# Cross-attention and expert feed-forward on one core: padding, contiguous back products, shares applied in the expert tiles

## The chip, the cores and the metric

The kernel runs on one core of one Trainium2 chip. Its time is device microseconds of one launch. Engines: TensorE (PE) multiplies matrices, VectorE (DVE) and ScalarE (ACT) do elementwise work, GpSimd (POOL) does small work and issues indirect DMAs, SyncE (SP) issues the other DMAs. PE's clock is granted by a throttle; a granted clock of 1.00 in the profile is 2.4 GHz, 0.50 is 1.2 GHz.

## The reference

There are 32 sequences of 128 tokens of 128 floats. Twice a residual is added: first cross-attention on a context, then a transformer layer whose feed-forward part goes to two of eight experts per token. Cut to what matters here:

```python
x = x + xattn(layernorm(x), ctx, mask, ...)          # block A
src = layernorm(x)
# block B, on src:
qkv = src @ in_proj_w.T + in_proj_b                  # q, k: the "back products" of block A
...                                                  # attention over the 32 sequences, out projection
x1 = ln(src + attn_out, ln1_g, ln1_b)
tok = x1.reshape(-1, d)
probs = softmax(tok @ gate_w.T + gate_b)
topv, topi = top_k(probs, 2)
topv = topv / sum(topv)                              # the two shares of a token
for e in range(E):
    h = relu(tok @ w1[e].T + b1[e]) @ w2[e].T + b2[e]
    moe_out = moe_out + combine[:, e:e + 1] * h      # combine holds the shares
out = x + ln(x1 + moe_out, ln2_g, ln2_b)
```

## The kernel before, in words

Every engine has one instruction queue, written by hand; semaphores order the engines. There are two blocks.

**Block A** (to 220.5 us of the profile) works on 8 groups of 4 sequences in a pipeline that is written out per engine: in iteration g the scores and softmax of group g, the projections of group g+1, the rest of the attention of group g-1 (`turn_rec`, `broadcast_rec`, `out_proj`), the transposes of group g-2 (`turn_src`), and the back products of group g-3 (`back_q` L826, `back_k` L832), which compute q and k of block B. `evac_src` (ACT, L344) writes the transposed rows of a group, src, into `src_all`, laid out dimension by token by sequence, so that one sequence's tokens lie 32 floats apart. The back products read it so, 512 columns at a time. They, the transposes and the broadcast share one PSUM bank, `r0`; only the very last products have other banks (`rear_bank`). The row sums of the softmax come from a tree of additions on POOL, and DVE reduces its last step (L501). DVE computes the layernorm's `shift` (L537) one iteration later. SP also writes six big fills of the region of sorted rows (L267) and the experts' weight tables (L259 to L263) between its loads.

**Block B** handles 8 chunks of 512 tokens: attention over the 32 sequences, layernorm, gate, the two picks of each token, their ranks, and a destination row for each. `scatter` on POOL (L1578) writes the rows (row, index) to `sorted_rows`, one region for each expert. Rows that nobody writes keep the fill, whose index lies outside and is dropped. DVE then computes a table (L1431 to L1445) of expert and first row for each tile.

The expert loop has 23 tiles of 512 rows. SP loads the weights (`load_weights`, L1118 and L1122) and the rows (`load_rows`, L1111). PE transposes the rows (L1795), multiplies with the first weights (L1807 to L1809), ACT applies relu (L1255), PE multiplies with the second weights (`expert_out`, L1818), DVE adds b2 (`add_b2`, L1489), and POOL scatters the results to `expert_rows`, four indirect DMAs a tile (L1597). A tile's `add_b2` waits until the scatters two tiles earlier have landed.

The output stage goes over the 8 chunks: SP loads both rows of each token (`load_y`, L1128), DVE weighs them with the shares and adds x1 (`weigh`, L1517 and L1522, four operations each), statistics (L1526 to L1531), POOL's rstd (L1606), DVE's shift and scale (L1535, L1540), ACT's normalization (L1263), POOL's last addition (L1613), SP's stores (L1133). SP sends the load for chunk c+5 behind the stores of chunk c.

## Time and profile before

| | us |
|---|---|
| median of 3 runs | 715.54 (713.71 to 717.22) |
| the profiled execution | 720.77 |
| its span | 719.0 |
| PE busy | 526.6 (73%) |
| DVE, ACT, POOL busy | 270.6, 270.4, 263.4 |
| block A, to | 220.5 |
| chunks of block B, to | about 467 |
| expert loop | 488.6 to 657 |
| output stage, to | 719.0 |

Rows of the timeline give the start and the length of an operation in us, engine, line, operation, output and inputs, the shape, and in brackets how long the engine was idle before and what released it. A tile's name is that of the memory that it lies in, so `src_all<-q_all` in the output stage is no tile of block A. "x4" are four instructions in a row that are shown as one.

### The profile page before, as it was taken

What the parts mean: (1) busy time and instruction counts of PE and PEld (TensorE: products, weight loads), DVE (VectorE), ACT (ScalarE), POOL (GpSimd) and SP (SyncE); (2) the same over time, 40 slices, a digit from 0 to 9 for tenths busy, and PEclk for the clock granted to TensorE, in tenths of its full rate; (3) what the DMA queues carried; (4) which work ended last, traced back from release to release, by engine and by line L of the source; (5) the groups of instructions that cost most, each with busy time, mean ns of one, the idle gap of its engine ahead of it and who ended that gap; (6) DMA issues with size and microseconds to landing.
All of it is one profiled execution on the core that took longest, in us unless ns stands there. A gap on an engine that the chain in (4) does not pass through costs nothing.

```text
span 719.0 us, 15987 instructions
## 1 busy us (share of the span) xinstructions
PE 526.6 (73%) x6397; PEld 406.7 (57%) x6397; DVE 270.6 (38%) x1010; ACT 270.4 (38%) x494; POOL 263.4 (37%) x272
## 2 busy tenths in 40 slices
PE   3779979999757887878778785407999999994000
PEld 2656745665524666657555564306988998983000
DVE  5755746543214252324232232521112221132893
ACT  1415544665443554233253321003343544341131
POOL 3335514534200004040422404440545555556253
PEclk9859878999655796567575665557999999998555
DMA  7803698555011001111111010153567667650452
GB/s 222 236 27 113 244 377 295 212 211 211 31 58 31 3 12 46 39 32 31 33 42 50 29 35 31 56 168 121 158 175 217 191 194 227 190 191 3 152 140 58
DMA packets 67933, 87.92 MB, mean 122 GB/s; under 512 B 9133, under 2 KB 40568, under 8 KB 67860
## 3 DMA queue, kind: packets, MB, share of 16 engines
q1 hardware_dynamic: 61380, 77.93, 34.0%
q0 software_dynamic: 4992, 8.54, 3.6%
q8 instruction: 51, 0.84, 0.5%
q10 hardware_dynamic: 1488, 0.43, 0.2%
q14 instruction: 22, 0.18, 0.1%
HBM read 44.18 MB, written 42.94 MB: 121 GB/s over the span
## 4 chain that ended last, share of the span: by engine, by line
PE 41%; issue 11%; ACT 4%; POOL 4%; DVE 3%; DMA 3%; SPq 1%; another core or an unknown queue 1%; POOLq 0%; ACTq 0%; DVEq 0%
PE bank L1818 10%; PE bank L1654 5%; PE bank_s L1637 5%; PE bank_s L1676 3%; PE bank L1694 2%; PE bank L1737 2%; PE bank L1717 2%; PE bank L1809 1%; PE bank L1701 1%; PE bank_s L1807 1%; PE bank_s L1809 1%; ACT k_bd L1169 1%; PE bank_s L1808 1%; DMA expert_rows<-ex,k_bd 1%; PE bank_s L1669 1%
## 5 line engine op out<-in xcount | busy, mean ns | idle before, releaser
L1597 POOL DMA_INDIRECT expert_rows<-ex,k_bd x92 | 90.9, 988 | 95.2 <-DVE ex L1489 72.7
L1818 PE MATMUL bank<-k_bd,k_all 128*128 128x128 f32 x736 | 86.6, 276 | 1.8 <-ACT k_all L1255 1.2
L1818 PEld LDWEIGHTS bank<-k_bd,k_all 128*128 128x128 f32 x736 | 84.0, 192 | 3.4 <-DVE ex L1489 2.4
L1578 POOL DMA_INDIRECT sorted_rows<-x_row,dest x64 | 62.3, 973 | 33.5 <-issue 17.6
L1255 ACT ACTIVATE k_all<-bank_s,k_bd 128x512 f32<-128x512 f32 x46 | 30.0, 685 | 91.0 <-PE bank L1809 45.1
L1567 POOL TENSOR_TENSOR rstd<-var,neg_half 128x4 f32<-128x4 f32 x8 | 8.3, 1032 | 151.7 <-DVE var L1357 151.7
L1176 ACT ACTIVATE v_bd<-bank 128x512 f32<-128x512 f32 x32 | 19.0, 594 | 95.7 <-PE bank L1654 87.1
L1654 PE MATMUL bank<-wv_m,src_all 128*32 128x128 f32 x1024 | 46.7, 339 | 9.7 <-ACT v_bd L1176 6.4
L1322 DVE TENSOR_REDUCE neg_max<-bank_s 128x16 f32<-128x512 f32 x32 | 20.6, 686 | 83.0 <-PE bank_s L1637 83.0
L1654 PEld LDWEIGHTS bank<-wv_m,src_all 128*32 128x32 f32 x1024 | 34.8, 137 | 18.9 <-ACT v_bd L1176 10.3
L1482 DVE TENSOR_TENSOR x_lo<-bank_s,x_hi 128x512 fp32r<-128x512 f32 x23 | 15.9, 692 | 77.8 <-ACT x_hi L1247 41.7
L1489 DVE TENSOR_TENSOR ex<-bank,k_bd 128x512 f32<-128x512 f32 x23 | 15.9, 692 | 71.9 <-remote 50.0
L1637 PE MATMUL bank_s<-k_bd,q_all 32*32 32x128 f32 x1024 | 35.7, 349 | 8.7 <-issue 7.9
L1676 PE MATMUL bank_s<-ident,ex 128*128 128x128 f32 x128 | 28.4, 396 | 12.0 <-issue 10.6
L646 POOL TENSOR_TENSOR tree<-ex_a 128x512 f32<-128x512 f32 x16 | 20.3, 1271 | 42.5 <-ACT ex_a L322 42.5
L1637 PEld LDWEIGHTS bank_s<-k_bd,q_all 32*32 32x32 f32 x1024 | 22.0, 131 | 21.4 <-issue 21.4
L1676 PEld LDWEIGHTS bank_s<-ident,ex 128*128 128x128 f32 x128 | 23.6, 209 | 16.6 <-issue 12.7
L1795 PE MATMUL bank_s<-ident,k_bd 128*128 128x128 f32 x92 | 14.4, 280 | 24.0 <-DMA k_bd<-sorted_rows 24.0
L328 ACT ACTIVATE pt_a<-bank_s 128x512 f32<-128x512 f32 x32 | 18.8, 597 | 31.7 <-PE bank_s L771 31.5
L1255 ACT ACTIVATE k_all<-bank,k_bd 128x512 f32<-128x512 f32 x46 | 29.8, 690 | 0.3 <-PE bank L1809 0.3
L493 DVE TENSOR_REDUCE neg_max<-bank_s 128x4 f32<-128x512 f32 x32 | 19.9, 683 | 25.7 <-PE bank_s L743 25.7
L1263 ACT ACTIVATE src_all<-src_all,shift,rstd 128x128 f32<-128x128 f32 x32 | 13.2, 482 | 43.1 <-DVE shift L1535 43.1
(219 smaller groups left out, 1136.7 us busy)
## 6 DMA issues: line engine op xcount, KB each, us to landing
sorted_rows<-fill SPq DMA_DIRECT2D x6, 3168.0 KB, 12.5
wr<-wtab_r SPq DMA_DIRECT2D x23, 512.0 KB
k_bd<-wtab_f SPq DMA_DIRECT2D x23, 322.0 KB
k_bd<-sorted_rows SPq DMA_DIRECT2D x23, 264.0 KB
residuals<-x SPq DMA_DIRECT2D x8, 512.0 KB, 3.1
q_all<-expert_rows SPq DMA_DIRECT2D x8, 512.0 KB, 3.7
x_t<-in_x SPq DMA_DIRECT2D x8, 256.0 KB, 6.1
c_t<-in_ctx SPq DMA_DIRECT2D x8, 256.0 KB, 4.6
```

What stands on the lines that cost most here:

```text
L328: nc.scalar.activation(pt[:, b, :], ps_s[:, b, :], ACT.Copy).then_inc(pt_sb, 1)
L493: nc.vector.tensor_reduce(neg_max[:, b * NH:(b + 1) * NH], ps_s[:, b, :].rearrange("p (h s) -> p h s", h=NH), AX_X, ALU.max, negate=True). ...
L646: nc.gpsimd.tensor_tensor(rows[:, :, :], probs[:, :, 0:64], probs[:, :, 64:128], ALU.add).then_inc(tree_sb, 1)
L1176: nc.scalar.activation(v_bd[:, c % 2, q * 4:q * 4 + 4, :, 0:32], v_ps[:, :].rearrange("p (t g n) -> p t g n", t=4, g=4), ACT.Copy).then_in ...
L1255: nc.scalar.activation(hid[:, j % 2, f, :], h_ps[f], ACT.Relu, bias=wf[:, j % WB, FC * P + f:FC * P + f + 1]).then_inc(h_sb, 1)
L1322: nc.vector.tensor_reduce(neg_max[:, u % 2, i * 16:(i + 1) * 16], ps_s[:, 2 * (u % 2) + i, :].rearrange("p (r s) -> p r s", s=S), AX_X, AL ...
L1578: nc.gpsimd.indirect_dma_start(xs[:, :], bass.IndirectOffsetOnAxis(dest[:, c, k, q:q + 1], 0), x_row[:, k, c * NQ + q, :], None).then_inc( ...
L1597: nc.gpsimd.indirect_dma_start(y_all[:, :], bass.IndirectOffsetOnAxis(xt[:, j % XB, q, D:D + 1].bitcast(U32), 0), y_sb[:, j % 2, q, :], No ...
L1637: mm = nc.tensor.matmul(ps_s[j * S:(j + 1) * S, g, q * P:(q + 1) * P], q_all[rows, c * CT + t, :], k_bd[rows, c % 2, t, :, :], start=(q == ...
L1654: mm = nc.tensor.matmul(v_ps[h * S:(h + 1) * S, i * P:(i + 1) * P], src_all[:, c * CT + q * 4 + i, :], wv_m[:, h, :], start=True, stop=True)
L1676: mm = nc.tensor.transpose(ps_s[:, g, q * P:(q + 1) * P], ex[:, g, q * P:(q + 1) * P], ident[:, :])
L1818: mm = nc.tensor.matmul(bank[:, q * D:(q + 1) * D], hid[:, j % 2, f, q * P:(q + 1) * P], wf[:, j % WB, f * P:(f + 1) * P], start=(f == 0 a ...
```

## The change

Four things are changed.

1. The six fills in block A and their set-up on POOL are gone. In block B one write pads a common place behind the regions, and eight writes on SP (`pad`) put 512 rows of fill behind each expert's rows. Their addresses are read from `starts`, a copy of the counts. `load_rows` waits for them (`filled`). Each region is larger by 512 rows, and the table has one link more, which bounds the rows.
2. `evac_src` writes the transposed rows contiguously (`src_t`, in the memory of `proj_rows`), the back products read that, and a copy on ACT (`keep_src`) writes `src_all` for block B.
3. At the end of block A the broadcast, `back_q` and `back_k` of the last groups use idle banks (`f0`, `f1`), the last group's row sums are four reductions on DVE (POOL's tree is left out for it), the last shifts come right behind their moments, and PE's and ACT's orders change.
4. The shares are worked out per chunk (`gap_exp` on ACT, `shares` on DVE) and travel in column D+1 of the rows. In the expert tiles, behind `add_b2`, `share_of` multiplies each 128 rows with their share and adds the token's row; half the usual denominator and four times the epsilon allow for the token's row being added twice. A scatter waits for its own 128 rows only. The output stage adds the two rows in one operation.

```diff
             def evac_src(g):
                 act.wait_ge(rear_ps, 3 * g + 1)
-                nc.scalar.activation(ts_of(src_all, g), r0[:, :].rearrange("p (s t) -> p s t", s=GB), ACT.Copy).then_inc(rear_sb, 1)
+                nc.scalar.activation(src_t[:, :], r0[:, :], ACT.Copy).then_inc(rear_sb, 1)
+
+            def keep_src(g):
+                act.wait_ge(rear_sb, 3 * g + 1)
+                nc.scalar.activation(ts_of(src_all, g), src_t[:, :].rearrange("p (s t) -> p s t", s=GB), ACT.Copy)
...
-                if g < 6:
-                    sp.dma_start(xs_blk[g * (XS_BLOCKS // 6):(g + 1) * (XS_BLOCKS // 6)].rearrange("n p x -> p n x"),
-                                 fill[:, :, :].rearrange("p q c -> p (q c)").unsqueeze(1).to_broadcast(
-                                     [P, XS_BLOCKS // 6, 4 * RW])).then_inc(filled, 16)
...
             def back_q(g):
                 pe.wait_ge(rear_sb, 3 * g + 1)
-                nc.tensor.matmul(rear_bank(g, f0)[:, :], proj_t[:, 0, :], ts_of(src_all, g), start=True, stop=True
+                if g == NG - 2:
+                    pe.wait_ge(enct_sb, NG)
+                nc.tensor.matmul(back_q_bank(g)[:, :], proj_t[:, 0, :], src_t[:, :], start=True, stop=True
                                  ).then_inc(rear_ps, 1)
...
+                else:
+                    for b in range(GB):
+                        dve.wait_ge(exp_sb, 4 * g + b + 1)
+                        ins = nc.vector.tensor_reduce(row_sum[:, b * NH:(b + 1) * NH],
+                                                      ex[:, b, :].rearrange("p (h s) -> p h s", h=NH), AX_X, ALU.add)
+                    ins.then_inc(recs_sb, 1)
...
+            def pad(e):
+                r = sp.value_load(starts[0:1, e:e + 1], min_val=0, max_val=E * REGION - TS)
+                sp.dma_start(xs[bass.ds(r, TS), :].rearrange("(p q) c -> p (q c)", q=SQ),
+                             fill[:, 0:SQ, :].rearrange("p q c -> p (q c)")).then_inc(filled, 16)
+
+            sp.wait_ge(fill_rdy, 3)
+            for e in range(E):
+                pad(e)
+            sp.wait_ge(table, 2 + TABLE)
             for j in range(WB):
                 load_weights(j)
+            sp.wait_ge(filled, 16 * E + 16)
             sp.wait_ge(scattered, 16 * 2 * NQ * NC)
...
+            def shares(c):
+                dve.wait_ge(gap_sb, c + 1)
...
+                nc.vector.tensor_scalar(half_den[:, :], gaps[:, c, :], 0.5, 0.5, ALU.mult, ALU.add).then_inc(wt_sb, 1)
+                dve.wait_ge(wt_sb, 3 * c + 1)
+                nc.vector.reciprocal(first, half_den[:, :]).then_inc(wt_sb, 1)
+                dve.wait_ge(wt_sb, 3 * c + 2)
+                nc.vector.tensor_tensor(x_row[:, 1, c * NQ:(c + 1) * NQ, D + 1], first, gaps[:, c, :], ALU.mult
+                                        ).then_inc(wt_sb, 1)
...
+            def share_of(j):
+                dve.wait_ge(yb_sb, j + 1)
+                for q in range(SQ):
+                    row = xt[:, j % XB, q, :]
+                    nc.vector.scalar_tensor_tensor(y_sb[:, j % 2, q, :], y_sb[:, j % 2, q, :], row[:, D + 1:D + 2],
+                                                   row[:, 0:D], ALU.mult, ALU.add).then_inc(ysb_rdy, 1)
...
+                nc.vector.tensor_tensor(z[:, c % 4, :, :], yk[:, c % YB, 0, :, :], yk[:, c % YB, 1, :, :], ALU.add
+                                        ).then_inc(z_sb, 1)
...
             def scatter(j):
-                pool.wait_ge(ysb_rdy, j + 1)
                 for q in range(SQ):
+                    pool.wait_ge(ysb_rdy, SQ * j + q + 1)
```

What this moves on PE at the end of block A. Before, from the last group's attention on (L785 is `attend`, L826 and L832 the back products, L753 `turn_rec`, L800 `broadcast_rec`, L809 `out_proj`, L821 `turn_src`):

```order
L785 MATMUL bank<-pt_a,v_tok 32x128 x16
L826 MATMUL bank<-src_all,proj_t 128x512
L753 MATMUL bank<-ident,row_rec 16x128
L800 MATMUL bank<-rec_t,spread 128x128 x4
L809 MATMUL bank<-wo_x,enc_t 128x128 x4
L832 MATMUL bank<-src_all,proj_t 128x512
L821 MATMUL bank<-ident,x 128x128 x4
```

The same place of the change (L842 and L849 are the back products, L765 `turn_rec`, L814 `broadcast_rec`, L823 `out_proj`, L835 `turn_src`):

```order
L797 MATMUL bank<-pt_a,v_tok 32x128 x16
L765 MATMUL bank<-ident,row_rec 16x128
L842 MATMUL bank<-proj_rows,proj_t 128x512
L849 MATMUL bank<-proj_rows,proj_t 128x512
L814 MATMUL bank<-rec_t,spread 128x128 x4
L823 MATMUL bank<-wo_x,enc_t 128x128 x4
L835 MATMUL bank<-ident,x 128x128 x4
```

The second back product of group 5 stood behind the last group's output projection and stands ahead of its broadcast; what follows (the last two groups' transposes and products) keeps its order.

On SP between the chunks and the experts, before (L1095 copies rows, L1115 reads the table, L1118 and L1122 load weights):

```order
L1095 DMA x_row<-x_row 128x4x128 x2
L1115 TENSOR_LOAD tab
L1115 ISA x2
L1118 ISA
L1118 DMA wr<-wtab_r 128x1024
L1122 ISA
L1122 DMA k_bd<-wtab_f 128x644
```

and in the change (L1157 and L1158 are one pad, which stands eight times in a row; L1133, L1136 and L1140 load weights):

```order
L1110 DMA x_row<-x_row 128x4x128 x2
L1157 TENSOR_LOAD starts
L1157 ISA x2
L1158 ISA
L1158 DMA sorted_rows<-fill 128x528
...
L1133 TENSOR_LOAD tab
L1133 ISA x2
L1136 ISA
L1136 DMA wr<-wtab_r 128x1024
L1140 ISA
L1140 DMA k_bd<-wtab_f 128x644
```

The first weights stand behind eight pads, 32 rows of the queue.

On DVE in the expert loop, before (L1482 is the low half of the transposed rows, L1489 `add_b2`):

```order
L1499 TENSOR_TENSOR wt<-wt,gaps 128x32
L1482 TENSOR_TENSOR x_lo<-bank_s,x_hi 128x512 x2
L1489 TENSOR_TENSOR ex<-bank,k_bd 128x512
L1482 TENSOR_TENSOR x_lo<-bank_s,x_hi 128x512
L1489 TENSOR_TENSOR ex<-bank,k_bd 128x512
```

and in the change (L1542 is `share_of`):

```order
L1490 TENSOR_SCALAR tab<-seen 128x23
L1527 TENSOR_TENSOR x_lo<-bank_s,x_hi 128x512 x2
L1534 TENSOR_TENSOR ex<-bank,k_bd 128x512
L1542 SCALAR_TENSOR_TENSOR ex<-ex,k_bd 128x128 x4
L1527 TENSOR_TENSOR x_lo<-bank_s,x_hi 128x512
L1534 TENSOR_TENSOR ex<-bank,k_bd 128x512
```

Four operations come in behind each `add_b2`, ahead of the next tile's low half, and the shares' three operations ahead of the loop are gone.

## Rows read from the trace of the kernel before

**Rows 1.** Stages: us, PE, PEld, DVE, ACT, POOL, clock, DMA share, GB/s

```profile
177.00:220.50 43.50, 29.62 (x111) 16.22 (x111) 7.40 (x27) 19.00 (x32) 6.91 (x8) 0.58 0.11 37
220.50:433.50 213.00, 172.85 (x3409) 129.06 (x3409) 73.38 (x326) 82.92 (x153) 47.49 (x52) 0.69 0.11 32
488.60:657.00 168.40, 160.77 (x1104) 144.80 (x1104) 34.73 (x51) 69.55 (x115) 86.66 (x88) 0.98 0.56 171
657.00:719.00 62.00, 0.00 (x0) 0.00 (x0) 40.29 (x155) 13.18 (x32) 25.40 (x20) 0.51 0.37 102
```

**Rows 2.** Timeline, PE, one running iteration: start, us, operation, [idle, releaser]

```profile
142.14 1.96 PE L832 MATMUL bank<-src_all,proj_t 128*128 128x512 f32 x2
...
145.43 1.12 PE L800 MATMUL bank<-rec_t,spread 16*128 16x128 f32 x8 [0.31 <-ACT k_all L355]
```

**Rows 3.** Timeline, PE, the output projection in a running iteration and in the tail

```profile
147.39 1.16 PE L809 MATMUL bank<-wo_x,enc_t 128*128 128x128 f32 x8 [0.26 <-DVE enc_t L510]
...
196.50 2.08 PE L809 MATMUL bank<-wo_x,enc_t 128*128 128x128 f32 x8 [0.84 <-DVE enc_t L510]
```

**Rows 4.** Timeline, DVE, block A, the wait for an input tile

```profile
104.04 0.29 DVE L442 BATCH_NORM_STATS2 stats<-x_t 128x6 f32<-128x128 f32 x1 [9.00 <-DMA x_t<-in_x]
```

**Rows 5.** Timeline, ACT, PE and DVE, end of block A

```profile
200.32 1.11 ACT L355 ACTIVATE k_all<-bank,vec 128x512 f32<-128x512 f32 x1 [6.49 <-PE bank L832]
...
205.13 2.07 PE L826 MATMUL bank<-src_all,proj_t 128*128 128x512 f32 x2 [1.11 <-ACT src_all L344]
...
213.10 1.12 PE L821 MATMUL bank<-ident,x 128*128 128x128 f32 x4 [2.62 <-ACT x L339]
...
219.15 1.07 DVE L542 TENSOR_SCALAR k_all<-bank,vec 128x512 f32<-128x512 f32 x1 [14.96 <-PE bank L832]
```

**Rows 6.** Timeline, DVE, POOL, SP's queue and PE, between chunks and experts

```profile
470.91 0.18 DVE L1445 SCALAR_TENSOR_TENSOR tab<-iota_f,seen 128x23 int32<-128x23 f32 x1 [0.34 <-DVE tab L1444]
...
476.67 0.96 POOL L1578 DMA_INDIRECT sorted_rows<-x_row,dest  x1 [0.30 <-issue]
...
483.01 3.64 SPq L1111 DMA_DIRECT2D k_bd<-sorted_rows  x4
...
488.60 0.69 PE L1795 MATMUL bank_s<-ident,k_bd 128*128 128x128 f32 x2 [22.28 <-DMA k_bd<-sorted_rows]
```

**Rows 7.** Timeline, DVE and POOL, expert loop

```profile
521.77 0.69 DVE L1489 TENSOR_TENSOR ex<-bank,k_bd 128x512 f32<-128x512 f32 x1 [3.63 <-remote]
...
523.23 0.98 POOL L1597 DMA_INDIRECT expert_rows<-ex,k_bd  x1 [2.49 <-DVE ex L1489]
...
644.49 1.89 DVE L1506 TENSOR_TENSOR v_bd<-v_bd,be 128x512 f32<-128x512 f32 x3
...
645.34 1.28 POOL L1597 DMA_INDIRECT expert_rows<-ex,k_bd  x1 [2.43 <-DVE ex L1489]
```

**Rows 8.** Timeline, DVE, POOL and SP's queue, output stage

```profile
668.38 1.14 DVE L1517 SCALAR_TENSOR_TENSOR src_all<-q_all,wt,x_row 128x128 f32<-128x128 f32 x4 [9.43 <-DMA q_all<-expert_rows]
...
672.79 1.13 DVE L1522 SCALAR_TENSOR_TENSOR src_all<-q_all,wt,src_all 128x128 f32<-128x128 f32 x4
...
681.48 1.80 SPq L1133 DMA_DIRECT2D out_x<-src_all  x4
...
683.74 1.46 POOL L1606 TENSOR_TENSOR rstd<-var,neg_half 128x4 f32<-128x4 f32 x1 [2.28 <-DVE var L1531]
...
684.24 1.13 DVE L1517 SCALAR_TENSOR_TENSOR src_all<-q_all,wt,x_row 128x128 f32<-128x128 f32 x4
...
685.18 1.32 POOL L1613 TENSOR_TENSOR src_all<-src_all,v_bd 128x512 f32<-128x512 f32 x1
...
685.29 2.14 DVE L1522 SCALAR_TENSOR_TENSOR src_all<-q_all,wt,src_all 128x128 f32<-128x128 f32 x4
...
688.68 0.68 DVE L1540 TENSOR_TENSOR src_all<-src_all,g 128x512 f32<-128x512 f32 x1
...
703.65 0.17 DVE L1531 TENSOR_SCALAR var<-mv 128x4 f32<-128x4 f32 x1
```

More of the change, by code:

```diff
@@ L90, in build @@
         tab = sb("tab", [P, 2, NT], I32)
+        starts = sb("starts", [P, E], I32)
+        fill = sb("fill", [P, 4, RW])
         with ExitStack() as heads:
@@ L386, in _ @@
                     weights_hi(8, r0)
+                if g == NG:
+                    evac_rec(g - 1)
                 if back:
                     evac_bq(g - 3)
-                if mid:
+                if head and mid:
                     evac_rec(g - 1)
@@ L423, in _ @@
                     evac_v(g + 1)
+                if turn:
+                    keep_src(g - 2)
                 if g == 1:
@@ L578, in _ @@
             stats_in(2)
-            for g in range(NG + 2):
+            for g in range(NG + 1):
                 head, front, mid = g < NG, g + 1 < NG, 1 <= g <= NG
@@ L612, in _ @@
                     moments(g - 1)
+                if g >= NG - 1:
+                    shifts(g - 1)
             last_back_k()
@@ L887, in _ @@
                     weights(8, r0)
-                if mid:
+                if head and mid:
                     turn_rec(g - 1)
@@ L918, in _ @@
                     weights(10, r0)
-                if head and mid:
+                if mid:
                     broadcast_rec(g - 1)
@@ L922, in _ @@
                     turn_probs(g, 0)
-                if head and mid:
+                if mid:
                     out_proj(g - 1)
@@ L1223, in _ @@
                     tokens(k - 2)
+                if odd and 2 <= k < NC + 2:
+                    gap_exp(k - 2)
                 head = u < UNITS
@@ L1239, in _ @@
                     exps(u, 1)
-            act.wait_ge(route, 5 * NC)
-            nc.scalar.activation(gaps[:, :, :], gaps[:, :, :], ACT.Exp).then_inc(table, 1)
             def tokens_hi(j):
@@ L1461, in _ @@
                         destinations(k - 2)
+                        shares(k - 2)
                     if 1 <= k <= NC:
@@ L1541, in scaled @@
                                         g2[:, :].unsqueeze(1).to_broadcast([P, NQ, D]), ALU.mult).then_inc(om_sb, 1)
-            dve.wait_ge(table, 3 + TABLE)
-            shares()
+            dve.wait_ge(table, 2 + TABLE)
             tokens_lo(0)
```

137 lines of the change are left out of this document (65 added, 72 removed).

## The prediction

> **What bounds the kernel now.** I read the busy table by stage first, then the timeline of PE in each stage, and last, wherever an instruction stood idle before it started, who released it. The reader is to see that each stage has a different limit. In the closing steps of block A [rows 1] (first line) PE is busy 29.6 of 43.5 us at a granted clock of 0.58, about half of full speed. In the expert loop [rows 1] (third line) PE is busy 160.8 of 168.4 us at 0.98, so little is free there. In the output stage [rows 1] (last line) PE does nothing and DVE is busy 40.3 of 62.0 us. One core runs one program, so what is saved in one stage is kept by the next unless a shared thing (a DMA queue, a port of SBUF) is late there. The profiled execution took 720.77 us, which is its span of 719.0 us and 1.77 us around it; it lies 5.23 us over the median of 715.54 us. I work out a difference in the profiled execution and take it off the median. A measurement of this kernel can tell about 0.5% (3.6 us) from no change.
>
> **Block A, contiguous source.** In the running iterations a group has two back products, each 512 columns read with a stride of 32 out of `src_all`, two passes each: 1.96 us [rows 2] (first line). Four products of 128 columns that are read contiguously (also 512 columns in two passes) took 1.16 us with the clock up [rows 3] (first line) and 2.08 us with the clock down [rows 3] (second line). So a product saves 0.8 us at full clock, and nothing at half clock, where a strided one in the tail takes 2.07 [rows 5] (second line). PE is the bound of a running iteration: the second product is followed within 0.31 us by the next matmuls that waited for its eviction [rows 2] (second line). I take 2 x 0.8 = 1.6 us for each of the three groups whose products stand in full iterations at full clock (the fourth product pair falls into the iteration in which DVE stood still for 9.0 us for an input tile [rows 4] and is hidden). That is -4.8 us. Bounds: 0 if the stride is not what costs, and -8 if the fourth pair counts too and the eviction's wait shrinks with it. The added copy on ACT (`keep_src`, strided out, 128x512, nearest row the strided eviction at 1.1 us [rows 5] (first line)) lies beside PE's projections of a later group, and nobody waits for `src_all` before block B; uncovered it would cost 1.1 us per group.
>
> **Block A, no fills.** The six fills sit on SP's queue; one of them stands between the input loads ahead of the 9.0 us wait [rows 4]. Five other table writes stand there too and stay. I take -1 us, from 0 to -2.3.
>
> **Block A, the end.** Before, the last three groups pass one after the other through one bank: transposes, eviction, product, eviction, product, eviction. ACT stands idle 6.49 us for a product, PE 2.62 us for the last group's normalized rows, and DVE's last eviction ends at 220.2 us after standing 14.96 us; from the start of the last transposes (213.1) to that end pass 7.1 us [rows 5]. The change puts the products of group 5 ahead of the last group's broadcast, in other banks, and has the shifts computed right behind the moments, so that the evictions of one group lie beside the products of another. I walked through the new order with the durations of these rows. The last group's shares come some 2.4 us later than now, since four reductions of 512 columns stand where one of 256 stood, and two products (4.1 us) stand ahead of its broadcast; but its rows are then normalized as soon as their shift is there, ahead of the second eviction of group 6, not behind it. The last transposes come near 209.3, and 7.1 us later the stage ends, near 216.4 instead of 220.2. I take -3.7 us (bounds -2 and -6). Block A together: -9.5 us.
>
> **Block B, chunks.** Per chunk an exp of 128x4 on ACT and three DVE operations of 128x4 (about 0.2 us each) are added; of these 213 us DVE is busy 73 and ACT 83, PE 173 [rows 1] (second line), so PE's work hides them until the last chunk, where the last scatter waits for them: +0.7 us (three steps of 0.2 us), kept inside the next term; uncovered in all eight chunks it would be 5.6.
>
> **The pads.** SP now issues eight writes of 264 KB at addresses read from `starts`, ahead of the first weights. Before, the table of the tiles is done at 471.1 us, six weight loads follow, and four row loads from 483.0; those are built as a pad is (a register load, an address, a DMA) and took 3.64 us from the first start to the last end, about 1.09 from one to the next (the last by itself some 0.35). Six loads at 1.09 are 6.5 us, so of the 11.9 us 5.4 were lost, and this while POOL's scatters ran, until 477.6. PE starts the experts at 488.6 us, after 22.28 us idle [rows 6]. The pads wait only for a copy at the head of the table's chain, so they begin near 469. If nothing hinders SP they take 8 x 1.09 = 8.7 us, which lie almost wholly in the time that SP lost before, and the loop starts about 1 us late. If SP loses beside the scatters the same share (5.4 of 6.5 us) of 469 to 477.6, 14 loads take 15.3 + 7.1 us and end at 491.4 instead of 483.0: +8.4 us. I take +6.5 us, nearer the second case since the pads lie beside the scatters (bounds 0 and +10).
>
> **The expert loop.** A tile's add of b2 (0.69 us) starts about 1.0 us after the last scatter of the tile before: POOL's next scatter starts at 523.23 after 2.49 us idle, so the last one ended at 520.74; the add starts at 521.77, and the scatter 0.77 us after its end [rows 7] (first two lines). With four scatters (0.98 us and 0.3 us of issue each) that makes a pace of 7.3 us, while PE is busy 160.8 / 23 = 7.0 us per tile [rows 1] (third line). The change puts four products on DVE behind the add, and the first scatter waits for the first of them. The nearest row for one is the weigh operation, 128x128 with a share, four in 1.14 us [rows 8] (first line): 0.28 us, and a semaphore step. So +0.3 us per tile, and over 22 tiles +6.6; three of the 23 adds come sooner, so +6 us (bounds 0 and +14).
>
> That DVE's products can stretch the scatters is shown by one scatter that began beside an operation with two SBUF inputs: 1.28 us in place of 0.98 [rows 7] (last two lines). Here the four products end about 0.86 us after the first, and the first scatter starts 0.77 us after it, so they overlap little. The Trainium skill, page "SBUF — State Buffer", section "Who interferes with whom", says that a DVE instruction with two SBUF inputs contends with a GpSimd instruction that reads SBUF, and that whoever issued first keeps the other out. The trace agrees with that: the scatter above grew by 0.30 us, and in the output stage four weigh operations grew from 1.13 to 2.14 us beside POOL's add. By that rule each tile could pay once more, about 0.3 us, which is the mechanism of the second rival.
>
> **The output stage.** From the first weigh operation at 668.38 to the last variance at 703.82 pass 35.4 us for eight chunks [rows 8]. The later chunks take 5.04 us, of which the two sets of weigh operations take 1.05 + 2.07 = 3.1. They become one add of 128x512, 0.61 to 0.68 us [rows 8] (line of L1540), so DVE needs 2.5 us per chunk, or 3.5 if POOL's add (1.32 us) holds it as it did before. POOL needs 1.46 + 1.32 = 2.8 us, and SP, which sends four stores and a load per chunk, had 1.80 us of stores [rows 8]. I take 3.25 us: 7 x 3.25 + 1.9 = 24.7 us, a gain of 10.7, less 0.2 for stores that bunch up: -10.5 us (bounds -2, if loads behind stores on SP's queue make 4.5 us per chunk, and -15.7 at 2.5).
>
> **Sum.** -9.5 + 6.5 + 6 - 10.5 = -7.5 us. The profiled execution would be 713.3, the median 708.0 us.
>
> **Rivals.**
> 1. The pads go out unhindered (0 to +1) and PE, not the scatters, stays the bound of the loop, so that the products on DVE are free (0): -9.5 + 1 + 0 - 10.5 = -19, or 696.5 us. For it: PE is busy 95% of the loop [rows 1], so the scatters are barely the bound. Against it: the add follows the last scatter in 19 of 22 tiles.
> 2. The slower side: DVE's products and POOL's scatters hold each other up at the shared port, in the expert loop. The net is zero when the loop loses 13.5 us, at 0.6 us per tile: 0.3 for the wait and 0.3 for one stretched scatter [rows 7] (last line). If all four scatters of a tile were stretched by 0.3, the tile would take 0.3 + 0.9 = 1.2 us more, 26 us in all instead of 6, and the time would be 728 us. Against it: scatters and products overlap by only 0.1 us.
> 3. The output stage is not paced by DVE: POOL's chain and the y loads behind the stores take 4.5 us per chunk. It gains 4 instead of 10.5: 714.5 us. For it: SP sends load and store in turn, and every later load comes right behind four stores.
> 4. The contiguous source is no faster, since the passes and not the stride cost 1.9 us: block A gains 4.7 instead of 9.5, and the time is 712.8 us. Against it: 1.16 us for as many columns [rows 3].
>
> **How the numbers follow.** Forecast 0.45, rival 1 0.25, rival 2 0.10, rival 3 0.10, rival 4 0.10. The likeliest case alone lies between 704 and 713. The range for 8 in 10 reaches past rival 1 and past rival 3: 695 to 718, which leaves out nearly all of rival 2 and the outer part of rival 1. Faster by over 0.5% means under 712.0: nearly all of rival 1 and most of the forecast's mass (0.25 + 0.41 = 0.66), and a little of rivals 3 and 4 (0.04), 0.70. Within 0.5% (712 to 719): the rest of the forecast, most of rivals 3 and 4 and a little of rival 2, 0.19. Slower: the rest of rival 2 and tails of the third, 0.11.
>
> **What would show it.** Block A must end near 211 instead of 220.2, with back products of about 1.1 us in the running iterations and 2.0 in the tail. PE should stand about 29 us before the first matmul of the experts; if it stands 22 as before, the pads cost nothing. Adds of b2 should come 7.6 us apart; 7.3 or less speaks for rival 1, 7.9 or more for rival 2, and then scatters over 1.1 us should be seen. In the output stage the variances should be 3 to 3.5 us apart. The forecast is wrong if PE waits for weights in the first tiles (pads too late) or if the scatters' pace ignores the new wait.

## The result and the profile after

| | before | changed |
|---|---|---|
| median | 716.38 us (10 runs) | 698.69 us (10 runs) |
| profiled execution's span | 719.0 | 700.5 |
| mean granted clock | 0.768 | 0.809 |

Taken over the faster executions of each kernel the ratio is 0.971, 95% interval 0.965 to 0.976 (17 to 25 us faster); that of the two medians is 0.975 (17.7 us). The forecast was 7.5 us. Single executions of either kernel lie up to 1.4% off their median, the profiled ones 0.5 to 0.6% above it, and PE's granted clock differs from one to the next; so stages are compared in the traces. The length of the stage of the chunks (229 to 238 us in all the kernels here) follows that clock in the main. PE's idle time in that stage does not: it is 49.4 us in the kernel before and 49.5 us in the one kernel below that also has no shares per chunk, and 51.6 to 54.2 us in the twelve kernels with them. So the operations on the shares, which were forecast to be hidden there, probably cost 2 to 5 us; what PE waits for was not followed.

I cut both traces at the same events (an event stands at its start, block A's last eviction at its end):

| from one event to the next | before, us | changed, us | difference | forecast |
|---|---|---|---|---|
| start to the last group's scores | 172.5 | 166.8 | -5.7 | -5.8 |
| to block A's last eviction | 47.8 | 34.2 | -13.6 | -3.7 |
| to POOL's last rstd of the chunks | 235.9 | 237.6 | +1.7 | 0 |
| to the experts' first matmul | 32.4 | 41.6 | +9.2 | +6.5 |
| to the last add of b2 | 168.5 | 167.6 | -0.9 | +6 |
| to the end | 61.9 | 52.7 | -9.2 | -10.5 |

The sum is -18.5 us. The stages of the changed kernel, with the columns of [rows 1] (us; PE, weight loads, DVE, ACT, POOL busy; granted clock; DMA share; GB/s):

```profile
166.80:201.00 34.20, 24.20 (x154) 15.13 (x148) 12.54 (x37) 23.09 (x39) 2.02 (x2) 0.85 0.14 47
201.00:438.60 237.60, 183.36 (x3520) 132.61 (x3520) 82.80 (x381) 86.04 (x166) 56.40 (x62) 0.74 0.11 34
480.20:647.80 167.60, 161.65 (x1104) 145.06 (x1104) 59.88 (x140) 68.72 (x115) 86.75 (x86) 0.98 0.58 173
647.80:700.50 52.70, 0.00 (x0) 0.00 (x0) 26.72 (x103) 13.18 (x32) 28.20 (x23) 0.53 0.41 120
```

The first line is the end of block A: its clock is 0.85, where the same stretch of the kernel before (172.5 to 220.3) had 0.62. In the last line DVE is busy 26.7 us; it was 40.3 in [rows 1]. Within the end of block A the clock fell to 0.50 for a while in both kernels and came back; then it stayed up for 6.8 us before and for 17.0 us in the changed kernel. These are the stretch at 1.00 and what follows it, first before, then changed:

```profile
187.40:194.20 6.80, 5.26 (x54) 3.15 (x53) 2.77 (x13) 4.34 (x7) 1.02 (x1) 1.00 0.02 4
194.20:220.30 26.10, 15.40 (x34) 6.94 (x32) 3.94 (x13) 9.33 (x14) 1.01 (x1) 0.50 0.12 40
```

```profile
180.10:197.10 17.00, 9.76 (x74) 5.83 (x73) 5.94 (x21) 13.05 (x22) 2.02 (x2) 1.00 0.15 52
197.10:201.00 3.90, 2.78 (x4) 0.65 (x2) 1.07 (x1) 1.69 (x2) 0.00 (x0) 0.56 0.15 50
```

The end of block A on PE and DVE in the timeline (start, us, operation, idle time before it and what ended that), to be read against [rows 5]:

```profile
184.53 1.02 PE L842 MATMUL bank<-proj_rows,proj_t 128*128 128x512 f32 x2
...
190.61 1.12 PE L842 MATMUL bank<-proj_rows,proj_t 128*128 128x512 f32 x2 [0.69 <-ACT proj_rows L345]
...
195.26 0.66 PE L835 MATMUL bank<-ident,x 128*128 128x128 f32 x4 [2.67 <-ACT x L340]
196.60 1.57 PE L842 MATMUL bank<-proj_rows,proj_t 128*128 128x512 f32 x2 [0.69 <-ACT proj_rows L345]
197.97 1.91 PE L849 MATMUL bank<-proj_rows,proj_t 128*128 128x512 f32 x2
...
199.92 1.07 DVE L558 TENSOR_SCALAR k_all<-bank,vec 128x512 f32<-128x512 f32 x1 [7.03 <-PE bank L849]
```

The products of groups 5 and 6 take 1.0 to 1.1 us, not 2.07, and the last transposes 0.66, not 1.12: the clock is up. The last group's two products take 1.57 and 1.91 us, since the clock falls at 197.1. PE still waits 2.67 us for the last group's normalized rows, as before (2.62); the wait of 2.62 us for those of group 6 is gone.

Between chunks and experts, against [rows 6] (SP's DMA issues, POOL's last scatter, PE's first matmul):

```profile
452.23 16.25 SPq L1158 DMA_DIRECT2D sorted_rows<-fill  x8
...
460.09 0.96 POOL L1613 DMA_INDIRECT sorted_rows<-x_row,dest  x1 [0.30 <-issue]
...
469.25 0.37 SPq L1136 DMA_DIRECT2D wr<-wtab_r  x1
...
474.19 3.65 SPq L1129 DMA_DIRECT2D k_bd<-sorted_rows  x4
...
480.17 1.11 PE L1834 MATMUL bank_s<-ident,k_bd 128*128 128x128 f32 x4 [31.39 <-DMA k_bd<-sorted_rows]
```

The eight pads take 16.25 us of SP's queue, twice the unhindered 8.7, and PE stands 31.39 us instead of 22.28. Two pads started beside the scatters (452.23 and 457.21), the other six after the scatters' end at 461.05, from 462.19 on and 1.1 us apart save the first two; the rows wait for SP.

The expert loop, against [rows 7] (POOL's scatters, DVE's add, ACT's relu):

```profile
505.37 0.98 POOL L1636 DMA_INDIRECT expert_rows<-ex,k_bd  x1 [0.30 <-issue]
...
507.35 0.69 DVE L1534 TENSOR_TENSOR ex<-bank,k_bd 128x512 f32<-128x512 f32 x1 [3.95 <-remote]
507.40 1.27 ACT L1286 ACTIVATE k_all<-bank_s,k_bd 128x512 f32<-128x512 f32 x2 [4.72 <-PE bank_s L1848]
...
509.20 0.98 POOL L1636 DMA_INDIRECT expert_rows<-ex,k_bd  x1 [2.85 <-DVE ex L1542]
...
513.05 0.98 POOL L1636 DMA_INDIRECT expert_rows<-ex,k_bd  x1 [0.30 <-issue]
...
513.54 0.69 DVE L1534 TENSOR_TENSOR ex<-bank,k_bd 128x512 f32<-128x512 f32 x1 [2.51 <-PE bank L1857]
```

Two things are to be seen. DVE's add and ACT's relu, which wait for different matmuls, start 0.05 us apart, 1.0 us after the last scatter's end (505.37 + 0.98). And the next add comes 6.19 us later, not 7.65: it starts 0.49 us after the start of the fourth scatter, before that has ended. The adds of the whole loop come 7.6 to 7.8 us apart (12 of 22) and mostly less otherwise, 7.08 on the mean; before, 7.3 with fewer short ones, 7.15 on the mean. The trace's record of semaphore updates tells more than the word "remote" does: what the add at 507.35 waits for is PE's own signal for that tile. PE's last matmul of the tile ended at 505.47, the signal was recorded at 507.32, and PE's signal for the relu 0.05 us behind it. Meanwhile PE went on with other matmuls. So the signals of PE come late, one close behind the other, and DVE and ACT start within 0.03 us of theirs.

The output stage on DVE and POOL, against [rows 8]:

```profile
668.52 0.87 DVE L1560 BATCH_NORM_STATS2 stats<-src_all 128x6 f32<-128x128 f32 x4
...
670.60 0.68 DVE L1556 TENSOR_TENSOR src_all<-q_all 128x512 f32<-128x512 f32 x1
...
671.53 1.26 POOL L1652 TENSOR_TENSOR src_all<-src_all,v_bd 128x512 f32<-128x512 f32 x1
...
675.78 0.69 DVE L1556 TENSOR_TENSOR src_all<-q_all 128x512 f32<-128x512 f32 x1 [2.29 <-DMA q_all<-expert_rows]
```

Chunks come 2.8 us apart while the rows are there, and then DVE waits 2.29 us for a load that SP had sent behind four stores: the third rival's mechanism, at two places (0.96 us at the second) and not in every chunk. From the first to the last variance pass 22.1 us; it was 32.0. The steps between them are 2.0, 2.1, 2.7, 2.8, 5.2, 4.7 and 2.7 us.

### The profile page after: what moved, and what is told of

It reads as the page before. It is cut to its first block, busy times and chain, and to the rows that moved or that the text cites. A ratio compares the mean times of both kernels' runs of the same rounds, so it can differ in the third digit from the quotient of the medians.

```text
span 700.5 us, 16103 instructions
## 1 busy us (share of the span) xinstructions
PE 505.6 (72%) x6397; PEld 393.7 (56%) x6397; DVE 288.0 (41%) x1072; ACT 274.0 (39%) x509; POOL 262.1 (37%) x266
## 4 chain that ended last, share of the span: by engine, by line
PE 47%; issue 9%; ACT 5%; DVE 3%; SPq 2%; DMA 2%; POOL 2%; POOLq 0%; ACTq 0%
PE bank L1857 12%; PE bank L1693 5%; PE bank_s L1676 5%; PE bank_s L1715 3%; PE bank L1733 3%; PE bank L1776 2%; PE bank L1756 2%; PE bank L1848 2%; PE bank_s L1846 2%; PE bank_s L1848 2%; PE bank L1846 2%; PE bank_s L1847 2%; PE bank L1847 2%; PE bank L1740 1%; PE bank_s L1834 1%
## 5 line engine op out<-in xcount | busy, mean ns | idle before, releaser
L1636 POOL DMA_INDIRECT expert_rows<-ex,k_bd x92 | 93.4, 1015 | 101.8 <-DVE ex L1542 79.3
L1676 PE MATMUL bank_s<-k_bd,q_all 32*32 32x128 f32 x1024 | 38.5, 323 | 17.8 <-issue 17.1
L1534 DVE TENSOR_TENSOR ex<-bank,k_bd 128x512 f32<-128x512 f32 x23 | 15.9, 692 | 68.8 <-remote 44.7
L1527 DVE TENSOR_TENSOR x_lo<-bank_s,x_hi 128x512 fp32r<-128x512 f32 x23 | 15.9, 692 | 61.6 <-ACT x_hi L1278 39.8
L329 ACT ACTIVATE pt_a<-bank_s 128x512 f32<-128x512 f32 x32 | 19.0, 597 | 34.9 <-PE bank_s L783 34.8
L1834 PEld LDWEIGHTS bank_s<-ident,k_bd 128*128 128x128 f32 x92 | 11.5, 143 | 34.8 <-DMA k_bd<-sorted_rows 32.2
L664 POOL TENSOR_TENSOR tree<-ex_a 128x512 f32<-128x512 f32 x14 | 17.8, 1272 | 31.0 <-ACT ex_a L323 31.0
L1278 ACT ACTIVATE x_hi<-bank_s 128x512 fp32r<-128x512 f32 x23 | 14.0, 608 | 33.0 <-PE bank_s L1834 33.0
L1715 PE MATMUL bank_s<-ident,ex 128*128 128x128 f32 x128 | 24.1, 349 | 3.7 <-ACT ex L1217 3.7
```

What stands on the lines that cost most here:

```text
L1636: nc.gpsimd.indirect_dma_start(y_all[:, :], bass.IndirectOffsetOnAxis(xt[:, j % XB, q, D:D + 1].bitcast(U32), 0), y_sb[:, j % 2, q, :], No ...
L1676: mm = nc.tensor.matmul(ps_s[j * S:(j + 1) * S, g, q * P:(q + 1) * P], q_all[rows, c * CT + t, :], k_bd[rows, c % 2, t, :, :], start=(q == ...
L1715: mm = nc.tensor.transpose(ps_s[:, g, q * P:(q + 1) * P], ex[:, g, q * P:(q + 1) * P], ident[:, :])
L1834: mm = nc.tensor.transpose(ps_s[:, j % 2, q * P:(q + 1) * P], xt[:, j % XB, q, 0:D], ident[:, :])
```

## Experiments

In every short diff the left side is the changed kernel, if nothing else is said. Ratios are to the kernel before, on the same chip, taken as above; the changed kernel has 0.971. Each kernel has one trace. The loop's code is the same in seven of the traces, and its mean goes from 7.08 to 7.28 us per tile in them, so a smaller difference in that mean shows nothing.

**The end of block A as before** (banks of the broadcast and of the two products, orders, shifts, row sums).

```diff
-            return f0 if g >= NG - 2 else r0
+            return f0 if g + 1 == NG else r0
...
-            return f1 if g >= NG - 3 else r0
+            return f1 if g + 1 == NG else r0
...
-                if g >= NG - 1:
-                    shifts(g - 1)
```

> The changed kernel with the end of block A as before (banks, order on PE and ACT, POOL's tree, shifts one iteration later); the rest of the change stays. Theory A (the end of block A gained 13.4 us because the new order also kept PE's clock at 1.00 there): the stretch from the last group's scores to the last eviction goes from 35 back to 45 to 49 us with a granted clock near 0.5 in its second half, and the time rises by 10 to 13 us. Rival (the order is worth the 3.7 us that were forecast, and the clock of that stretch differs by chance from execution to execution): the stretch is about 39 us at a clock of 1.00, and the time rises by about 4 us.

Measured: ratio 0.983 (0.978 to 0.988). The stretch from the last scores to the last eviction takes 43.0 us instead of 34.2 at a clock of 0.69, and 0.50 in its last 13 us. So the clock fell as theory A has it, and the stretch came out 2 us shorter than its 45 to 49.

**The strided source back** (the added copy on ACT is gone as well).

```diff
-                nc.scalar.activation(src_t[:, :], r0[:, :], ACT.Copy).then_inc(rear_sb, 1)
+                nc.scalar.activation(ts_of(src_all, g), r0[:, :].rearrange("p (s t) -> p s t", s=GB), ACT.Copy).then_inc(rear_sb, 1)
...
-                nc.tensor.matmul(back_q_bank(g)[:, :], proj_t[:, 0, :], src_t[:, :], start=True, stop=True
+                nc.tensor.matmul(back_q_bank(g)[:, :], proj_t[:, 0, :], ts_of(src_all, g), start=True, stop=True
```

> The changed kernel with the strided source of the back products (no extra copy on ACT); the rest stays. Theory A: products of 1.9 instead of 1.0 to 1.1 us, 18.5 instead of 16.9 us per running iteration (+5 us), and, with the clock up in the end of block A, +2 to +4 us there as well: 7 to 9 us slower than the changed kernel. Rival (only the running iterations count, as forecast): 5 us slower.

Measured: ratio 1.000 (0.996 to 1.003), more than expected. In its trace a product takes 1.9 us, the scores of two running groups come 18.5 us apart (16.9 with the contiguous source; one step took 22.2), and the end of block A takes 43.7 us at a clock of 0.65. The span is 10 us over the changed kernel's. By the medians of all executions (714.3 of 717.4 us here, 698.7 of 716.4 there) the two are 2% apart; what is over the 10 us has no stage in the trace that I can name.

So the new end alone (this kernel) takes the end of block A from 47.8 to 43.7, the contiguous source alone (the one above) to 43.0, and both together to 34.2. The last figure is no accident of one execution: in nine other kernels here that have both it is 32.7 to 34.9. The other three have one trace each. The three stretches:

```profile
172.50:220.30 47.80, 33.20 (x156) 17.59 (x148) 10.48 (x34) 20.87 (x35) 6.91 (x8) 0.62 0.19 67
```

(before),

```profile
166.20:209.20 43.00, 28.70 (x156) 16.42 (x148) 10.48 (x34) 23.20 (x39) 6.90 (x8) 0.69 0.11 38
```

(old end, contiguous source),

```profile
169.30:213.00 43.70, 33.41 (x156) 18.63 (x148) 12.53 (x37) 21.16 (x35) 2.01 (x2) 0.65 0.11 37
```

(new end, strided source). The clock (third number from the right) is low in each. In the last one it was 1.00 from 184.5 to 191.3 and then 0.50 to the end, though PE's order is that of the changed kernel; so the order alone did not keep the clock up.

**The clock by itself.** The left side here is the kernel with the old end; matmuls without use are put where PE waits.

```diff
+            def filler(n):
+                for _ in range(n):
+                    nc.tensor.transpose(ps_s[:, 0, 0:P], ident[:, :], ident[:, :])
...
                 if g == NG:
+                    filler(7)
                     broadcast_rec(g - 1)
+                    filler(5)
                     out_proj(g - 1)
...
             def turn_src(g):
+                if g >= NG - 2:
+                    filler(14)
```

(and 5 ahead of three of the four products of the last two groups)

> The changed kernel with the end of block A as before, and with 5 to 14 transposes of a constant, whose results nobody reads, in the places where PE waits there (from the last group's turn of the reciprocals on); they add PE work and no result. Theory A (the old order costs 43 instead of 34 us mostly because PE's idle gaps let the clock go to 0.50): the granted clock stays near 1.00 until the last transposes, products take 1.0 to 1.1 us, and the stretch falls to 36 to 39 us, though PE does more. Rival (the order itself costs it): the stretch stays at 43 us or grows, whatever the clock.

Measured: the stretch takes 37.3 us, at a clock of 0.91.

```profile
168.50:205.80 37.30, 29.04 (x211) 20.23 (x203) 10.48 (x34) 23.32 (x39) 6.89 (x8) 0.91 0.13 43
```

```profile
194.34 0.71 PE L831 MATMUL bank_s<-ident 128*128 128x128 f32 x5
195.19 1.13 PE L837 MATMUL bank<-proj_rows,proj_t 128*128 128x512 f32 x2
```

The clock was 1.00 in every 6 us from 184 to 208, and the products take 1.13 us with the same order in which they took 2.08. Of the 8.8 us between the old and the new end (43.0 to 34.2), 5.7 thus come back with the clock, and 3.1 are left for the order, which is near the 3.7 forecast for it. The split is rough: the fillers take PE's time too, and in the changed kernel the last two products ran mostly at half clock, here none. The kernel's whole time (ratio 0.990, 0.986 to 0.995, against 0.983 with the old end) shows no gain from it; in its trace the expert loop took 7.28 us per tile, 5 us more than with the old end, and why stays open.

**Fills in block A, no pads.**

```diff
+                if g < 6:
+                    sp.dma_start(xs_blk[g * (XF // 6):(g + 1) * (XF // 6)].rearrange("n p x -> p n x"),
...
-            sp.wait_ge(fill_rdy, 3)
-            for e in range(E):
-                pad(e)
```

> The changed kernel with the six large fills in block A again and without the eight pads; the rest stays. Theory A (the pads delay the weights and rows of the first tiles): the stand of PE ahead of the experts goes from 31 back to about 22 us, block A is 0 to 1 us longer, and the time falls by 8 to 9 us. Rival (SP would have lost that time beside POOL's scatters anyway, so the stand has another cause): it stays near 30 us, and the time changes by less than 2 us.

Measured: ratio 0.958 (0.953 to 0.963), the fastest kernel of the study. PE stands 23.12 us, and the stretch from the last rstd to the first matmul of the experts is 33.2 us instead of 41.6:

```profile
455.04 0.34 SPq L1150 DMA_DIRECT2D wr<-wtab_r  x1
...
458.33 3.63 SPq L1143 DMA_DIRECT2D k_bd<-sorted_rows  x4
...
463.31 1.12 PE L1845 MATMUL bank_s<-ident,k_bd 128*128 128x128 f32 x4 [23.12 <-DMA k_bd<-sorted_rows]
```

And the fills cost nothing where they stood: the wait for the input tile of [rows 4], 9.00 us before, is as long without the fills as with them.

```profile
102.51 0.29 DVE L451 BATCH_NORM_STATS2 stats<-x_t 128x6 f32<-128x128 f32 x1 [8.81 <-DMA x_t<-in_x]
```

(the changed kernel), and

```profile
100.41 0.29 DVE L461 BATCH_NORM_STATS2 stats<-x_t 128x6 f32<-128x128 f32 x1 [8.92 <-DMA x_t<-in_x]
```

(with fills). It was run once more beside another kernel, below.

**Pads from ACT's queue** (the DMAs too are issued by ACT).

```diff
-                r = sp.value_load(starts[0:1, e:e + 1], min_val=0, max_val=E * REGION - TS)
+                r = act.value_load(starts[0:1, e:e + 1], min_val=0, max_val=E * REGION - TS)
```

> The changed kernel with the eight pads on ACT's DMA queue instead of SP's. Theory A (the stand ahead of the experts is SP's queue, one step after the other): the weights go out beside the pads, PE's first matmul comes 5 to 8 us earlier after the last chunk, and the time falls by 5 to 8 us. Rival (each queue is slowed by POOL's scatters and the pads' data must land before the rows anyway): pads still end near the same time, the gain is under 2 us.

Measured: ratio 0.980 (0.973 to 0.988). In the trace the stretch is 38.1 us, 3.5 less than in the changed kernel, between the two expectations; the whole time shows no gain.

```profile
447.70 15.94 ACTq L1291 DMA_DIRECT2D sorted_rows<-fill  x8
```

```profile
461.98 0.45 SPq L1140 DMA_DIRECT2D k_bd<-wtab_f  x1
470.34 3.64 SPq L1129 DMA_DIRECT2D k_bd<-sorted_rows  x4
```

The pads take 15.9 us on ACT's queue too, beside scatters that ended at 457.3 (three of them start at 447.70, 448.79 and 450.49, the fourth at 455.44, the fifth at 459.68), and SP, done with the weights at 462.4, waits until 470.3 before it loads rows. What it waits for are probably the pads: the last is issued at 463.6, so their landing would take some 6.7 us more. Both theories were half right.

**Shares in the output stage as before.**

```diff
-                share_of(j)
...
-                nc.vector.tensor_tensor(z[:, c % 4, :, :], yk[:, c % YB, 0, :, :], yk[:, c % YB, 1, :, :], ALU.add
+                    nc.vector.scalar_tensor_tensor(z[:, c % 4, q, :], yk[:, c % YB, 0, q, :], wt[:, 0, n:n + 1],
+                                                   x_row[:, 0, n, 0:D], ALU.mult, ALU.add).then_inc(z0_sb, 1)
```

> The changed kernel with the shares applied in the output stage as before (no products in the expert tiles); the rest stays. Theory A (PE, not the scatters, sets the mean pace of the expert loop, so that the products cost nothing): the loop stays at 7.1 us per tile on the mean, the output stage is 9 us longer, and the time rises by 8 to 10 us. Rival (the scatters' chain paces the loop, as forecast): the loop is 6 us shorter, the output stage 9 to 10 longer, and the time rises by only 3 to 4 us.

Measured: ratio 0.986 (0.981 to 0.991). The variances span 32.0 us (22.1 in the changed kernel); the loop takes 7.01 us per tile on the mean, with steps of 7.3 and shorter ones between. So the shares gain 9.9 us in the output stage and cost 1.2 behind the loop (the last scatter starts 7.5 instead of 6.3 us after the last add). In the loop they cost 0.07 us per tile by these two traces, 1.6 us in all; the kernel before, which has no products there either, took 7.15, so no price clear of the scatter is shown. The 6 us of the rival are not there.

**The products done twice** (the first into an unused tile).

```diff
+                    nc.vector.scalar_tensor_tensor(x_extra[:, q, :], y_sb[:, j % 2, q, :], row[:, D + 1:D + 2],
+                                                   row[:, 0:D], ALU.mult, ALU.add)
```

> The changed kernel with every product of the expert tiles done twice (the first into an unused tile), so that the first scatter of a tile waits 0.3 us more and DVE works 1.1 us more per tile. Theory A (PE sets the mean pace): in the stretches the adds come 7.95 us apart, with more short ones between, and the mean stays within 0.15 us of 7.1. Rival (a wait ahead of the scatters is paid in every tile): the mean rises by 0.3 us, 6 to 7 us in all.

Measured: ratio 0.973 (0.965 to 0.980), 6.87 us per tile, with steps of 6.4, 7.1 and 7.9 us, which is below both expectations. The price of the wait is below nothing here; the forecast's term does not exist on the mean. In nearly every tile one scatter now took 1.13 us, which probably comes from the longer overlap with the products.

**PE made lighter** (a third of the first expert layer is left out).

```diff
-                    nc.tensor.matmul(h_ps[f], hi, x_lo[:, j % 2, :], start=False, stop=False)
-                    nc.tensor.matmul(h_ps[f], lo, x_hi[:, j % 2, :], start=False, stop=True).then_inc(h_rdy, 1)
+                    nc.tensor.matmul(h_ps[f], hi, x_lo[:, j % 2, :], start=False, stop=True).then_inc(h_rdy, 1)
```

> The changed kernel without the third product of the first expert layer (weights' low half by rows' high half is left out), which takes about 1.6 us of PE per tile. Theory A (PE sets the mean pace, the scatter chain of 7.65 us only runs behind): the mean falls below 7.1 us per tile, to 6 or 6.5, since the chain is reset whenever it falls behind PE. Rival (the scatter chain is a floor): every add comes 7.65 us after the one before and the mean rises to 7.6.

Measured: ratio 0.963 (0.957 to 0.969), 6.72 us per tile. The mean fell by 0.36 us where PE's busy time fell by 0.7 us per tile (7.03 to 6.32; the expected 1.6 us are four matmuls of 0.4 us, which overlap in the trace): neither PE nor the chain of scatters is the bound. Theory A on the loop fell with this.

**Four result buffers**, in the kernel with fills (the left side here).

```diff
-        y_sb = over(ex[:, :, :], "p g n -> p (g n)", 0, [2, SQ, D])
+        y_sb = over(ex[:, :, :], "p g n -> p (g n)", 0, [4, SQ, D])
...
-                if j >= 2:
-                    dve.wait_ge(sent[j % 2], 16 * SQ * (j // 2))
+                if j >= 4:
+                    dve.wait_ge(sent[j % 4], 16 * SQ * (j // 4))
```

> The version with the fills in block A and without pads, and four buffers in place of two for the tiles' results, so that an add of b2 waits for the scatters of four tiles earlier. Theory A (PE sets the mean pace of the expert loop; the add is late behind the scatters, but not because their data have not landed): adds stay 7.65 us apart in stretches with shorter ones between, 7.1 us on the mean, and the time is within 3 us of the version with fills alone. Rival (the add waits for the landing of the scatters of two tiles before): the stretches of 7.65 us go, the adds come 6.8 us apart, and the time falls by 5 to 8 us.

Measured: ratio 0.970 (0.964 to 0.975), no faster than with two (0.958); 7.28 us per tile, and steps of 7.6 us as before. Theory A expected the time within 3 us of the kernel with two, and it is more; why stays open. The "remote" that the profile names as the releaser of the add is not the landing of old scatters.

**Direct writes in place of scatters** (rows go to consecutive places, not to their tokens').

```diff
-                    nc.gpsimd.indirect_dma_start(
-                        y_all[:, :], bass.IndirectOffsetOnAxis(xt[:, j % XB, q, D:D + 1].bitcast(U32), 0),
...
+                    nc.gpsimd.dma_start(y_all[r0w:r0w + P, :], y_sb[:, j % 2, q, :]).then_inc(sent[j % 2], 16)
```

> The changed kernel with the four indirect scatters of an expert tile replaced by four direct writes of as many bytes from POOL's queue, to consecutive rows (so a token's rows are not put in their place). Theory B (while POOL builds an indirect scatter, PE's results reach DVE and ACT 1 to 2 us late, and that, not the landing of the data nor PE's own work, makes the 7.6 us steps): adds of b2 follow PE's last matmul within 0.1 us, come 6.8 us apart, and the loop falls from 7.1 to 6.8 us per tile, 6 to 7 us in all. Rival (the loop's mean is PE's own pace with its waits for ACT and banks): adds stay 7.1 us apart on the mean.

Measured: ratio 0.965 (0.954 to 0.976). All adds but the last come 6.75 to 6.79 us apart. PE and DVE in its loop:

```profile
498.99 3.74 PE L1855 MATMUL bank<-k_bd,k_all 128*128 128x128 f32 x32
```

```profile
496.00 0.69 DVE L1534 TENSOR_TENSOR ex<-bank,k_bd 128x512 f32<-128x512 f32 x1 [2.11 <-PE bank L1855]
...
502.76 0.69 DVE L1534 TENSOR_TENSOR ex<-bank,k_bd 128x512 f32<-128x512 f32 x1 [2.11 <-PE bank L1855]
509.52 0.69 DVE L1534 TENSOR_TENSOR ex<-bank,k_bd 128x512 f32<-128x512 f32 x1 [2.11 <-PE bank L1855]
```

PE's last matmul ends at 502.73 and the add starts at 502.76. With scatters the add came up to 2.9 us after it. Theory B's expectation came true, and the DVE products are still in this kernel: without scatters they cost nothing either.

**Later scatters**, in the kernel with fills (left).

```diff
             def scatter(j):
+                if j + 1 < NT:
+                    pool.wait_ge(h_sb, 4 * (j + 1) + 4)
```

> The version with the fills in block A and without pads, in which the first scatter of a tile also waits until ACT has finished the relu of the next tile. Theory B (PE's signals come late to DVE and ACT only while POOL builds scatters): the signals of the next tile's first layer then come before the scatters, only the end of the second layer falls among them; the mean falls from 7.1 to 7.2 us per tile to 6.8 to 6.95, 5 us in all. Rival (later scatters only make the chain longer): the mean rises to 7.5 us or more.

> The version with the fills in block A and without pads once more, on the same chip as the one with late scatters, to compare the two. All theories: 8 to 14 us faster than the changed kernel, ratio to the kernel before 0.955 to 0.97.

Measured: late scatters 0.972 (0.966 to 0.977), the kernel with fills again 0.958 (0.952 to 0.964). The late scatters' loop takes 7.27 us per tile, from the eighth step on with steps of 4.7 and some 10 us in turn: one tile's add comes 0.04 us behind PE, the next one's 3.4 us, behind two tiles' scatters. Theory B's expectation failed, and so did the rival's 7.5 us: moving the scatters moves which signals are late.

## Why the forecast was wrong

**The end of block A is the step that failed most**: "I walked through the new order with the durations of these rows (...)", which were durations at half clock. The stretch lost 13.6 us, not 3.7. The order was worth about what the walk gave (3.1 to 4.1 us), but the walk held fixed the one thing that the change moved: the clock was 1.00 from 180.1 to 197.1 us, and the products of groups 5 and 6, which I had priced at 2.07, took 1.0 to 1.1. The fillers show that the clock by itself is worth 5.7 us with the order unchanged. What kept it up in the changed kernel is argued only: the back products of group 5 fill PE's idle stretch of 1.2 us ahead of the last broadcast and the wait for group 6's rows is gone, but with the strided source the same order did not keep it up. "Nothing at half clock" was right of a product (2.07 strided, 2.08 contiguous) and wrong as the price of the contiguous source in the tail: the products were mostly no longer at half clock, and ACT's eviction into contiguous rows, for which the forecast had no term, took 0.60 instead of 1.02 us, so that PE waited 0.69 instead of 1.11 us for it.

**The expert loop**: "+0.3 us per tile, and over 22 tiles +6.6" took a pace for a bound. The stage changed by -0.9 us where +6 was forecast. The steps did grow by the forecast amount (7.3 to 7.65 us), but the step is only repeated until a signal of PE falls into another place among the scatters; then a short one follows. With shares there are more short ones, and the mean, 7.15 before, 7.0 to 7.3 in all the kernels with four scatters and full PE work save the one with products done twice (6.87), does not follow the wait. The forecast took the add to stand behind the scatters as their chain; what it stands behind is a late signal of PE. Rival 1 was near in the loop and for the wrong reason: PE's own pace (6.76 us, seen without scatters) is not reached. That its 696.5 us came near the 698.7 is luck: it had the pads 8 us too cheap and the end of block A 10 us too dear.

**The pads** were forecast at +6.5 and came to +9.2, near the bound of +10; the kernel without them gives 8.4 of that back. The hindered case was the right one: beside the scatters two pads started in 9 us, where eight at 1.09 would take 8.7, and six followed behind them. Rival 1's other half, pads at no cost, was wrong. **The running iterations** (-5.7, forecast -5.8) came as worked out in the three iterations that the forecast counted: 16.9 to 17.0 us instead of 18.5, -4.7 in all against -4.8, so rival 4 is out. The rest of the agreement is luck: the fills gave nothing, the estimate of -1 for them was one too many, and what stands in its place fell in the first groups, where the time to the last group's scores goes from 162 to 171 us among the kernels with the contiguous source, with fills and without. **The output stage** (-9.2, forecast -10.5) is near by two errors of opposite sign: DVE's pace was 2.0 to 2.8 us per chunk and not 3.25, two chunks of 5.2 and 4.7 us by the third rival's mechanism made up for it, and the first rows came 2.0 us later after the last add (13.3 us, 11.3 before). Rival 3's own price did not add up: 4.5 us per chunk gives a gain of 2, as the bound beside the forecast says, and not 4. **Rival 2** (stretched scatters) shows only beside the additions of `be2`, where two scatters took 2.68 and 2.50 us; beside the products nearly all took 0.98. The Trainium skill, "SBUF — State Buffer", section "Who interferes with whom", tells that such an overlap blocks one of the two; the trace agrees in these two places, while a scatter at 650.10, also beside such additions, took 1.02. The forecast that the products overlap little held.

By the profile the wrong terms add up to -9.9 for the end of block A, -6.9 for the loop, +2.7 for the pads, +1.7 for the chunks, +1.3 for the output stage, and +0.1; that is the 11 us between -7.5 and -18.5.

## What to carry to other kernels

Where PE's rows show half clock in a stretch with short waits, price a change there twice, once with the durations shown and once with those at full clock; useless matmuls in the waits tell how much of the stretch is the clock's. A repeated step of an engine chain is a bound only if nothing in it ever comes early: count the short steps before multiplying. Work that stands on a DMA queue where the queue has time (six fills in block A) cost nothing here, and a ninth of their data at the one place where everything waits for the queue cost 8 us.

## What the runs showed of the hardware that was not expected

- While POOL issues indirect scatters, DVE and ACT start up to 2.9 us after the PE work that they wait for by its rows: in 17 of 22 tiles of the changed kernel the add starts either 0.46 to 0.50 or 1.91 to 2.08 us after the start of a tile's fourth scatter, and in 13 tiles ACT's relu starts 0.05 us behind the add. The semaphore updates show where the time goes: PE's signal is recorded up to 2.9 us after the matmul's end, held signals come 0.05 us apart (528.79, 528.84, 528.89, 528.94 and 528.99 us), and the add starts 0.02 to 0.03 us after its own. With direct writes of the same bytes the signal is recorded 0.01 to 0.02 us after the matmul's end. What holds PE's signals back stays open.
- DMA issues with an address from a register are slowed beside scatters, on SP's queue and on ACT's: eight took 16.25 and 15.94 us, with scatters beside the first 9 to 10 us, where eight at 1.09 are 8.7. Beside the scatters two went out on SP's queue and four on ACT's, of which two came 1.09 us apart; whether issues with fixed addresses are slowed too was not tried.
- Five to fourteen matmuls without use in gaps of 1 to 3 us kept the clock at 1.00 where it had been mostly 0.50 and shortened the stretch by 5.7 us.
